# State update of a graph network layer: half of the gates computed during the record scatter, two weights folded into one, 16-bit turning of masks in the messages, and another split of the second record scatter

### What is the reference?

```python
def layer_0(h, edge_indices, edge_attr):          # h = layernorm(x)
    row, col = edge_indices
    edge_in = concatenate([h[row], h[col], edge_attr], axis=-1)
    msg = relu(edge_in @ W1.T + b1) @ W2.T + b2
    agg = segment_sum(msg, row, num_segments=3125)
    gx = agg @ W_ih.T + b_ih                      # 3 x 256 columns
    gh = h @ W_hh.T + b_hh
    xr, xz, xn = split(gx, 3);  hr, hz, hn = split(gh, 3)
    r = sigmoid(xr + hr);  z = sigmoid(xz + hz)
    n = tanh(xn + r * hn)
    return (1 - z) * n + z * h
x = x + layer_0(layernorm(x), ...)
x = x + mixture_of_8_experts(layernorm(x))        # top 2 of 8
x = x + graph_attention(layernorm(x), src, dst)
x = x + small_mixture(layernorm(x))
```

### What was edited?

The 768 gate columns that depend on the old state alone (`h @ W_hh.T` and the biases) are computed in `hidden_gates`, in the phase of the record scatter, and stored to DRAM; `gru_phase` loads them back. W2 and W_ih are multiplied into one matrix on the chip (`fold_weights`), with b2 folded to a row that is multiplied by each node's edge count (column 256 of `m.acc`), and b_ih's last third to a row that is multiplied by a column of ones (column 257). `gru_phase` is rewritten without loops. In the messages ScalarE casts the mask to 16 bits before TensorE turns it, a record is loaded in two transfers (two words, and 64 attributes) in place of one, and ScalarE no longer packs the attributes; the lags of the later stages rise by one. The sums are cleared in the message phase. The second scatter is split 5, 2 and 19 groups (state update, router, experts) in place of 9 and 17. The blank records are written in 22 transfers in place of 11. Two PSUM tiles of `spread_edges` are shared by its two calls, and its two small transfers become `bring_buckets`. In the diff the removed lines of `gru_phase` are left out; they are in the listing above.

```diff
-EARLY = 9
+EARLY, MIDDLE = 5, 7
...
-    some, some2 = 40, 29
+    some, some2 = 20, 29
...
-        rec = [a.sb(f"m_rec{b}", [B, 2, REC]) for b in range(U // 2)]
+        attr = [a.sb(f"m_attr{b}", [B, 2, EA]) for b in range(U // 2)]
+        tail = [a.sb(f"m_tail{b}", [B, 2, 2]) for b in range(U // 2)]
...
-        attr = [a.sb(f"m_attr{b}", [B, 2, EA]) for b in range(2)]
+        thin = [a.sb(f"m_thin{b}", [B, T], BF16) for b in range(4)]
...
-        p_oh = [a.ps(f"m_poh{b}", [T, 512]) for b in range(2)]
+        p_oh = [a.ps(f"m_poh{b}", [T, 1024], BF16) for b in range(2)]
...
-                sp.dma_start(rec[b][:, :, :], recs[bass.ds(q * B, 2 * B), :].rearrange("(h p) c -> p h c", h=2)
-                             ).then_inc(rec_in[b], 16)
+                two = recs[bass.ds(q * B, 2 * B), :].rearrange("(h p) c -> p h c", h=2)
+                with nc.allow_non_contiguous_dma(reason="two words of each record"):
+                    sp.dma_start(tail[b][:, :, :], two[:, :, EA:REC]).then_inc(rec_in[b], 16)
+                sp.dma_start(attr[b][:, :, :], two[:, :, 0:EA]).then_inc(rec_in[b], 16)
...
+                dve.wait_ge(rec_in[b // 2], 32 * (k + 1))
                 after(dve, summed, q - U + 1)
-                nc.vector.tensor_scalar(oh[b][:, :], m.ramp[:, 0:T], rec[b // 2][:, b % 2, EA:EA + 1], None,
+                if isinstance(k, int) and q < 5:
+                    nc.vector.memset(m.acc[:, 5 * q:5 * q + 5, 0:D + 1], 0.0).then_inc(zeroed, 1)
+                    nc.vector.memset(m.acc[:, 5 * q:5 * q + 5, D + 1:D + 2], 1.0)
+                nc.vector.tensor_scalar(oh[b][:, :], m.ramp[:, 0:T], tail[b // 2][:, b % 2, 0:1], None,
                                         ALU.is_equal).then_inc(marked, 1)
...
-            pipelined(dve, EB, [(7, take, NT - 1), (4, add), (0, mark)], U, m.src_tile)
+            pipelined(dve, EB, [(8, take, NT - 1), (5, add), (0, mark)], U, m.src_tile)
...
-            def pack(k, b):
+            def narrow(k, b):
                 q = U * k + b
-                if b % 2 == 0:
-                    act.wait_ge(rec_in[b // 2], 16 * (k + 1))
-                    after(act, turned, q - 3)
-                    nc.scalar.copy(attr[b // 2 % 2][:, :, :], rec[b // 2][:, :, 0:EA]).then_inc(packed, 1)
+                act.wait_ge(marked, q + 1)
+                after(act, turned, q - 3)
+                nc.scalar.copy(thin[b % 4][:, :], oh[b][:, :]).then_inc(thinned, 1)
...
-            pipelined(act, EB, [(5, relu), (2, copy), (0, pack)], U)
+            pipelined(act, EB, [(6, relu), (3, copy), (1, narrow)], U)
...
-                pe.wait_ge(marked, q + 1)
+                pe.wait_ge(thinned, q + 1)
                 after(pe, copied, q - 1)
                 if b % 2 == 0:
-                    pe.wait_ge(packed, (U // 2) * k + b // 2 + 1)
-                    nc.tensor.transpose(p_t[b // 2 % 2][:, 0:B], attr[b // 2 % 2][:, :, :].rearrange("p h a -> p (h a)"),
+                    pe.wait_ge(rec_in[b // 2], 32 * (k + 1))
+                    nc.tensor.transpose(p_t[b // 2 % 2][:, 0:B], attr[b // 2][:, :, :].rearrange("p h a -> p (h a)"),
                                         m.ident[:, :])
-                nc.tensor.transpose(p_oh[b % 2][:, 0:B], oh[b][:, :], m.ident[:, :]).then_inc(turned, 1)
+                nc.tensor.transpose(p_oh[b % 2][:, 0:B], thin[b % 4][:, :], m.ident_b[:, :]).then_inc(turned, 1)
...
-            pipelined(pe, EB, [(6, segment), (3, sum_up, NT - 1), (1, turn)], U, m.src_tile)
+            pipelined(pe, EB, [(7, segment), (4, sum_up, NT - 1), (2, turn)], U, m.src_tile)
...
+def gru_phase(nc, m, gates, shared=None):
+
+    H = 2 * D
+    with phase(nc, shared) as a:
+        sT = [a.sb(f"g_sT{b}", [B, 2, T]) for b in range(2)]
+        cT = [a.sb(f"g_cT{b}", [2, T]) for b in range(2)]
+        gate = [a.sb(f"g_gate{b}", [T, 3 * D]) for b in range(4)]
+        rz = [a.sb(f"g_rz{b}", [T, H]) for b in range(2)]
+        cand = [a.sb(f"g_cand{b}", [T, D]) for b in range(2)]
+        part = a.sb("g_part", [T, D])
+        p_s = [a.ps(f"g_ps{b}", [B, 512]) for b in range(2)]
+        p_rz = [a.ps(f"g_prz{b}", [T, 512]) for b in range(2)]
+        p_n = [a.ps(f"g_pn{b}", [T, 512]) for b in range(2)]
+        gate_in = [a.sem(f"g_gate_in{b}") for b in range(4)]
+        (turned, copied, gated, preact, opened, pre_n, squashed, mixed, chain_n, chain_x) = (a.sem("g_" + s) for s in (
+            "turned", "copied", "gated", "preact", "opened", "pre_n", "squashed", "mixed", "chain_n", "chain_x"))
         block = a.block()
 
         @block.sync
         def _(sp):
+            for t in range(NT):
+                after(sp, pre_n, t - 3)
+                sp.dma_start(gate[t % 4][:, :], gates[t * T:(t + 1) * T, :]).then_inc(gate_in[t % 4], 16)
 
         @block.tensor
         def _(pe):
+            def turn(t):
+                after(pe, copied, t - 1)
                 for j in range(2):
+                    nc.tensor.transpose(p_s[t % 2][:, j * T:(j + 1) * T], m.acc[:, t, j * B:(j + 1) * B],
+                                        m.ident[0:T, 0:T])
+                nc.tensor.transpose(p_s[t % 2][0:2, 256:256 + T], m.acc[:, t, D:D + 2],
+                                    m.ident[0:T, 0:T]).then_inc(turned, 1)
+
+            def multiply(t):
+                b = t % 2
                 pe.wait_ge(copied, t + 1)
                 after(pe, preact, t - 1)
                 after(pe, pre_n, t - 1)
+                for out, h in ((p_rz[b][:, 0:H], slice(0, H)), (p_n[b][:, 0:D], slice(H, 3 * D))):
+                    for j in range(2):
+                        nc.tensor.matmul(out, sT[b][:, j, :], m.fold[:, j, h], start=(j == 0), stop=False)
+                    last = nc.tensor.matmul(out, cT[b][:, :], m.fold_rows[:, h], start=False, stop=True)
+                last.then_inc(gated, 1)
+            in_order(NT, [(1, multiply), (0, turn)])
 
         @block.scalar
         def _(act):
+            def copy(t):
                 act.wait_ge(turned, t + 1)
+                after(act, gated, t - 1)
+                nc.scalar.copy(cT[t % 2][:, :], p_s[t % 2][0:2, 256:256 + T])
+                nc.scalar.copy(sT[t % 2][:, :, :].rearrange("p k n -> p (k n)"), p_s[t % 2][:, 0:2 * T]).then_inc(copied, 1)
+
+            def open_gates(t):
                 act.wait_ge(preact, t + 1)
+                nc.scalar.activation(rz[t % 2][:, :], rz[t % 2][:, :], ACT.Sigmoid).then_inc(opened, 1)
+
+            def squash(t):
                 act.wait_ge(pre_n, t + 1)
+                nc.scalar.activation(cand[t % 2][:, :], cand[t % 2][:, :], ACT.Tanh).then_inc(squashed, 1)
+            in_order(NT, [(2, open_gates), (0, copy), (3, squash)])
 
         @block.vector
         def _(dve):
+            def pre(t):
+                b = t % 2
+                dve.wait_ge(gated, t + 1)
+                dve.wait_ge(gate_in[t % 4], 16 * (t // 4 + 1))
                 after(dve, mixed, t - 1)
+                nc.vector.tensor_tensor(rz[b][:, :], p_rz[b][:, 0:H], gate[t % 4][:, 0:H], ALU.add).then_inc(preact, 1)
+
+            def pre_new(t):
+                b = t % 2
                 dve.wait_ge(opened, t + 1)
+                nc.vector.tensor_tensor(cand[b][:, :], gate[t % 4][:, H:], rz[b][:, 0:D], ALU.mult).then_inc(chain_n, 1)
+                dve.wait_ge(chain_n, t + 1)
+                nc.vector.tensor_tensor(cand[b][:, :], cand[b][:, :], p_n[b][:, 0:D], ALU.add).then_inc(pre_n, 1)
+
+            def mix(t):
+                b = t % 2
                 step = steps(dve, chain_x, 4 * t)
                 dve.wait_ge(squashed, t + 1)
+                step(nc.vector.tensor_tensor(part[:, :], m.hn[:, t, :], cand[b][:, :], ALU.subtract))
+                step(nc.vector.tensor_tensor(part[:, :], part[:, :], rz[b][:, H // 2:H], ALU.mult))
+                step(nc.vector.tensor_tensor(part[:, :], part[:, :], cand[b][:, :], ALU.add))
+                step(nc.vector.tensor_tensor(m.x[:, t, :], m.x[:, t, :], part[:, :], ALU.add))
+                nc.vector.bn_stats(m.stats[:, t, :], m.x[:, t, :]).then_inc(mixed, 1)
+            in_order(NT, [(2, pre), (3, mix), (2, pre_new)])
...
-            pool.wait_ge(m.filled, 16 * (EB // 40))
+            pool.wait_ge(m.filled, 16 * (EB // 20))
...
+def bring_buckets(nc, m, name, bucket_dram, row, blocks, shared=None):
+
+    with phase(nc, shared) as a:
+        stored = a.sem(name + "stored")
+        block = a.block()
+
+        @block.scalar
+        def _(act):
+            act.wait_ge(m.bucketed[name], 1)
+            with nc.allow_non_contiguous_dma(reason="a few hundred block numbers"):
+                act.dma_start(bucket_dram.rearrange("(i p) -> p i", p=B), m.bucket[name][:, :]).then_inc(stored, 16)
+            act.wait_ge(stored, 16)
+            act.dma_start(row[:, :], bucket_dram.rearrange("(a n) -> a n", a=1)[:, 0:blocks]).then_inc(stored, 16)
+            act.wait_ge(stored, 32)
+
+
+def fold_weights(nc, m, w2, b2, w_ih, b_ih, shared=None):
+
+    H = 2 * D
```

(173 more changed lines are left out.)

122 lines of the change are left out of this document (13 added, 109 removed).

### What does the profiler show before the change?

The page is one execution under the profiler, slowest core; times in us unless marked ns, Lnnn a source line. Parts: engine busy times, 40 slices in busy tenths (PEclk is TensorE's granted clock), DMA queues, the critical chain, the costliest instruction groups (busy, mean ns, idle before and its releaser), DMA issues. The chain is left out here.

```text
span 2977.5 us, 53318 instructions
## 1 busy us (share of the span) xinstructions
PE 1940.8 (65%) x10366; PEld 1546.1 (52%) x10367; DVE 1753.1 (59%) x5814; ACT 993.0 (33%) x3238; POOL 1896.0 (64%) x2013
## 2 busy tenths in 40 slices
PE   0015000089999999998365999990556676666787
PEld 0002000077878778665365999990345554555455
DVE  8728860067777777567331222224768887888556
ACT  0001000055555555433201333330334454544442
POOL 3767777767766666477157777737367777777320
PEclk9998555599999999999557999995779899988799
DMA  6244222144444444500622111113244444446100
GB/s 243 49 102 94 56 49 56 42 125 129 121 116 118 115 116 115 158 1 1 226 58 63 37 38 38 36 32 77 61 98 106 106 106 105 106 105 126 14 14 30
DMA packets 336233, 252.06 MB, mean 85 GB/s; under 512 B 252811, under 2 KB 291907, under 8 KB 333682
## 3 DMA queue, kind: packets, MB, share of 16 engines
q0 software_dynamic: 82816, 146.48, 19.1%
q1 hardware_dynamic: 245456, 97.32, 12.8%
q10 hardware_dynamic: 7842, 7.06, 0.8%
HBM read 189.45 MB, written 60.54 MB: 84 GB/s over the span
## 5 line engine op out<-in xcount | busy, mean ns | idle before, releaser
L1372 POOL DMA_INDIRECT sb_a_got<-scratch_table,sb_a_rec x464 | 449.7, 969 | 176.3 <-issue 121.3
L558 POOL DMA_INDIRECT sb_m_got<-scratch_b_table,sb_m_rec x440 | 419.1, 952 | 198.0 <-DVE sb_m_msg L581 92.6
L1925 POOL DMA_INDIRECT scratch_recs<-sb_rec,sb_ss_pos x384 | 370.6, 965 | 131.2 <-issue 119.3
L1491 PE MATMUL ps_a_po<-sb_a_got,sb_a_probT 128*125 128x258 f32 x928 | 291.5, 442 | 180.0 <-issue 120.2
L380 POOL DMA_INDIRECT scratch_recs<-sb_sd_rec,sb_sd_pos x272 | 272.0, 1000 | 95.3 <-issue 81.5
L1491 PEld LDWEIGHTS ps_a_po<-sb_a_got,sb_a_probT 128*125 128x125 f32 x928 | 178.0, 213 | 232.0 <-issue 162.0
L642 PE MATMUL ps_m_seg<-sb_m_msg,sb_m_oh 128*125 128x257 f32 x880 | 263.6, 381 | 17.8 <-issue 17.4
L632 PE MATMUL ps_m_pre<-sb_w1c,sb_m_attrT 128*128 128x256 f32 x880 | 262.9, 380 | 0.3 <-ACT sb_m_ohT L606 0.3
L624 PE MATMUL ps_m_pt<-sb_ident,sb_m_attr 128*128 128x128 f32 x220 | 60.6, 276 | 300.5 <-issue 300.5
L581 DVE TENSOR_TENSOR sb_m_msg<-ps_m_pre,sb_m_got 128x256 f32<-128x256 f32 x440 | 186.7, 424 | 104.0 <-PE ps_m_pre L634 101.6
L587 DVE TENSOR_TENSOR sb_acc<-sb_acc,ps_m_seg 125x257 f32 x440 | 186.1, 423 | 68.8 <-issue 39.4
(11 more groups left out here) (330 smaller groups left out, 4566.4 us busy)
## 6 DMA issues: line engine op xcount, KB each, us to landing
scratch_recs<-sb_fs_blank SPq DMA_DIRECT2D x11, 1320.0 KB, 16.5
sb_m_rec<-scratch_recs SPq DMA_DIRECT2D x220, 66.0 KB
sb_rec<-in_edge_attr SPq DMA_DIRECT2D x26, 512.0 KB
sb_w1s<-in_L_ffn_W SPq DMA_DIRECT2D x8, 1024.0 KB, 12.9
sb_w2s<-in_L_ffn_W SPq DMA_DIRECT2D x8, 1024.0 KB, 11.6
sb_a_got<-scratch_table,sb_a_rec POOLq DMA_INDIRECT x464
scratch_tokens<-sb_t_blank SPq DMA_DIRECT2D x7, 1024.0 KB
sb_e_tok<-scratch_tokens SPq DMA_DIRECT2D x56, 128.0 KB, 2.0
```

What stands on the lines that cost most here:

```text
L558: nc.gpsimd.indirect_dma_start(out=got[b][:, :], out_offset=None, in_=b_table, in_offset=bass.IndirectOffsetOnAxis(ap=rec[b // 2][:, b % 2 ...
L1372: nc.gpsimd.indirect_dma_start(out=got[b][:, h, :], out_offset=None, in_=table, in_offset=bass.IndirectOffsetOnAxis(ap=rec[b][:, h, 1:2].b ...
L1491: last = nc.tensor.matmul(p_o[b % 2][:, 0:HC], probT[b % 4][:, h * T:(h + 1) * T], got[b][:, h, :], start=(h == 0), stop=(h == 1))
L1925: nc.gpsimd.indirect_dma_start(out=recs, out_offset=bass.IndirectOffsetOnAxis(ap=at.bitcast(U32), axis=0), in_=rec[b][:, g, :], in_offset= ...
```

### How fast was the old version?

| What | Value |
|---|---|
| Median of the runs | 2972.99 us |
| The profiled execution's own time | 2979.39 us |
| Its span | 2977.5 us |
| Mean granted TensorE clock, as a share of full speed | 0.863 |
| Busy over the span: TensorE, GpSimd, VectorE, ScalarE | 1940.8, 1896.0, 1753.1, 993.0 us |
| Record scatter, 75 to 600 us: GpSimd, VectorE, TensorE, ScalarE busy | 381.16, 252.26, 57.78, 19.65 us of 525 |
| Messages, 700 to 1200 us: TensorE, VectorE, GpSimd, ScalarE busy; DMA share | 484.11, 364.69, 341.74, 288.97 us of 500; 0.45 |
| Router, 1460 to 1480 us: TensorE, GpSimd busy; DMA share | 20.00, 0.00 us of 20; 1.05 |
| Experts, 1600 to 1850 us: TensorE, GpSimd busy | 246.32, 187.06 us of 250 |

### What was predicted before the run?

The prediction took TensorE and GpSimd as the state update's limits and TensorE as the messages'. Savings of 80, 12 and 2 us less 8, 5 and 3 gave 2893 us, with a warmer router clock 2888 us, between 2858 and 2925.

### Faster or slower?

Run time went up by 4.4%.

The changed kernel takes 3103.77 us (median of four runs, 3099.26 to 3112.77), against 2973.36 us before (median of four runs, one more than in the table above): 1.0442 times as long, with a 95% interval from 1.0415 to 1.047. It is slower by 130 us where 85 us less had been forecast.

What follows compares the result with a forecast made beforehand.

Steps and rivals of the forecast that it cites:

- The step that failed: State update, TensorE: three wide and three narrow products take 4.2 us a tile; 25 tiles take 105 us and a few.
- GpSimd's half of the step: State update, GpSimd: 80 scatters at 1.34 us take 107 us, where 144 scatters and idle time took 194 us.
- the term: State update: the whole stage takes about 120 us in place of 200, a saving of 80 us.
- Both limits: State update before the change: TensorE full for some 170 us, GpSimd's scatters 194 us; the change shortens both.
- The stored gates: Record scatter: the old-state half fits where TensorE and ScalarE are empty; its stores and weight loads may cost 5 to 10 us.
- The messages: Message stage: TensorE is the limit; 16-bit turning saves at most 24 us, of which 12 us were taken.
- The way to slower that the prediction named: Messages: split record loads make transfers the limit, adding 100 us, about 3000 us in all; chance of slower 0.05.
- The moved groups: Second scatter: groups moved to the router fill about 43 us of free GpSimd; two added to the experts show about 5 us.
- The sum: Whole kernel: 80 and 12 us saved, 2 from earlier blanks, less about 8, 5 and 3 lost: near 2893 us.
- a warmer clock in the router: Router: a little gain that takes the forecast from near 2893 us to 2888 us.

### Why was the prediction wrong?

**Main cause.** The kernel became slower because the rewritten state update runs as a closed chain over TensorE, ScalarE and VectorE: 326.4 us in place of 204.4 us, where about 120 us had been predicted. In each of its 25 tiles TensorE worked 9.7 us and then waited 4.1 us for a copy, a tanh, five steps of mixing and the new candidate. Swapping two stages in ScalarE's program order, and nothing else, took the kernel from 3103.77 to 2953.8 us; swapping two in VectorE's order in its place gave 2946.86 us (one run).

**The step that failed** is "keeps three and three, 4.2 us; 25 tiles take 105 us and a few for filling the pipeline", said of a tile's three wide and three narrow products on TensorE (512 and 256 columns). It takes an engine's summed work for the stage's time, and takes for granted that TensorE stays full because it was full before. The in-order lists of the new code were not followed round. They show the loop: TensorE's list has the products ahead of the next tile's turning, ScalarE's has the copy of the turned sums ahead of the tanh, VectorE's has the mixing, which needs the tanh, ahead of the candidate, and TensorE's next products wait for that candidate. The old kernel had the turning ahead of the gate products, so its copies did not have to wait for them, and TensorE was busy 99.81 us of 100; this is read from its code and trace, and that order alone was not tried in the new code. GpSimd's half of the step held: 80 scatters in 105 us, against 107.

**The clock made most of the loss.** TensorE's work in a tile was 9.7 us at a granted clock near 0.5, that is 1.2 GHz. With four useless products of 512 columns put into each tile's idle time and the chain left as it was, the clock was 1.00, a tile took 9.2 us, the stage 241.4 us and the kernel 3007.33 us. So of the 122 us that the stage lost, 85 came with the clock, and 37 would have been lost at full clock. With the orders mended the stage takes 141.4 us (below); against that the closed chain costs 100 us at full clock, and the low clock 85 more. The Trainium skill ("TensorE: Matmul & The Clock Gate", "What's actually happening") says that the clock is throttled by default and that recent activity of the engine releases it; the run with the useless products agrees, 1.00 against 0.55. The prediction had taken durations from a stretch at 2.4 GHz and had not asked whether the new order would keep it.

**The size of the term was off too.** With TensorE's turning put ahead of its products and ScalarE's tanh ahead of its copy, the kernel took 2911.19 us and the update 141.4 us: a tile takes 4.9 us on a full TensorE, not 4.2, since the turning (0.37 us) was left out of the sum and a narrow product takes 0.56 us on average, not half of a wide one's 0.94. Start and tail take some 18 us, where about 15 were allowed: 11.4 us pass between TensorE's last product and the next stage, and the first tile, at 1.2 GHz, takes 4.6 us more than the others. Of the orders tried this brought the most: 63 us in the update and 62 in all against the kernel before, where 80 and 85 were predicted.

**Both limits were real.** With both orders mended but 144 scatters left beside the update, the kernel took 2971.66 us, as before the change: TensorE was done near 1355 us, and GpSimd issued its last scatter at 1425.3 us. So in this kernel the rewritten update gains only with the other record split.

**The stored gates** cost less than was said. They were computed where TensorE and ScalarE had been empty, from 307 to 538 us, and the scatter stage ended at 600.7 us in place of 598.9: 1.8 us more, where 5 to 10 were reckoned, less 2 gained by writing the blank records in smaller transfers. The two were not told apart.

**The messages** gained 7.4 us, not 12, and not by the 16-bit turning. The prediction took half of what the shorter turning could give, for the next weight load might keep some of it. The next product gave back all of it: a pair of blocks took 2.72 us before and after. From the start of that product's weight load to the start of the product behind it 0.53 us passed before and 0.54 us after, which points to the weight load; no run tests it. The Trainium skill ("TensorE: Matmul & The Clock Gate", "Back-to-back issue gap") says that the spacing in a stream of weight loads and products is set by both; the trace agrees, 0.11 + 0.43 us before and 0.05 + 0.49 us after for the turning and that product. What was gained lies mostly at the starts of the loop, where TensorE's queue reads the block numbers: 1616 ns before, 1367 ns after, 23 times, 5.7 us, and TensorE's idle time there fell from 17.4 to 11.1 us. Why these reads became shorter was not tried.

**The way to slower that the prediction named**, the split record loads, did not happen: in the messages the DMA share rose from 0.45 to 0.50, and the stage became shorter.

**The moved groups** came out right: the router with dispatch and token sending took 1.1 us more (3 reckoned), the experts 3.7 us (5 reckoned). With the groups put back alone, on top of the mended orders, the experts took 426.1 us in place of 427.5, and the router's stage 155.2 us both times.

**The sum** has a slip: its own terms give 2895 us, not 2893. The 5 us from there to 2888, for a warmer clock in the router, are shown by no run: the granted clock of that stage was 0.50 before and after.

### What carries over to other kernels?

When a stage is rewritten as a software pipeline over in-order engines, write down each engine's list for one step and follow the waits round until they come back to the first engine: if the loop holds work of every engine, the stage takes their sum and not the longest. Put what the next engine waits for ahead of what only finishes old tiles, on every engine. An idle TensorE can pay twice, as its granted clock can fall too (here from 1.00 to 0.55), so a summed busy time at 2.4 GHz is a forecast only where the new order keeps the engine full.

### What had not been expected of the hardware

Small gaps can go with a low clock. With only the tanh put ahead of the copy, TensorE idled 0.6 us in a tile, was busy 91 us of 100, and the granted clock was 0.84; with the turning put ahead of the products as well, no gap was left and it was 1.00. But with useless products in the idle time of the closed chain TensorE idled 0.66 us in 9.2 us and the clock was 1.00. The same order can also hold either level: with the tanh ahead of the copy and the old record split, TensorE ran at 0.50 from 1230 to 1290 us, busy 18.80 us of every 20, and only then rose to what the same order has with the new split (0.83). So the idle share alone does not tell the clock, and what does is not shown here. The columns are microseconds, busy time of TensorE, of its weight loads, VectorE, ScalarE and GpSimd, granted clock, DMA share and GB/s.

```profile
1230.00:1250.00 20.00, 18.80 (x30) 6.88 (x29) 5.10 (x11) 3.77 (x8) 14.98 (x18) 0.50 0.15 42
1250.00:1270.00 20.00, 18.80 (x30) 6.88 (x28) 7.13 (x16) 2.69 (x8) 15.13 (x18) 0.50 0.13 38
1270.00:1290.00 20.00, 18.80 (x31) 7.38 (x30) 7.14 (x16) 2.69 (x8) 14.95 (x18) 0.51 0.13 38
1290.00:1310.00 20.00, 18.20 (x50) 7.65 (x49) 10.58 (x24) 4.04 (x12) 14.92 (x19) 0.91 0.20 58
...
1330.00:1350.00 20.00, 18.20 (x45) 7.27 (x45) 10.70 (x24) 4.04 (x12) 15.43 (x16) 0.83 0.19 55
```

A product with two rows, as the folded biases need, costs no less here than one with 128. In the order that keeps TensorE full (turning ahead of the products, tanh ahead of the copy) these follow one another; each product is two instructions:

```profile
1300.83 1.12 PE L710 MATMUL ps_g_prz<-sb_fold_rows,sb_g_cT 2*125 2x512 f32 x2
1301.87 1.13 PE L709 MATMUL ps_g_pn<-sb_fold,sb_g_sT 128*125 128x256 f32 x4
...
1303.93 1.88 PE L709 MATMUL ps_g_prz<-sb_fold,sb_g_sT 128*125 128x512 f32 x4
1305.74 0.69 PE L710 MATMUL ps_g_prz<-sb_fold_rows,sb_g_cT 2*125 2x512 f32 x1
```

Two products with 128 rows take 1.81 us to the next start, 0.90 us each. The one with two rows takes 1.04 us, from 1300.83 to the next product's start at 1301.87. The two bias products of a tile take 1.04 and 0.63 us, a third of TensorE's 4.9 us.
